# Graph attention on one core: a head's exponents go to its partitions through DRAM instead of through TensorE

### What does this kernel compute?

```python
# layer 0: 8 heads of 32 channels
q = (x @ Wq + bq).reshape(n, H, C); k = (x @ Wk + bk).reshape(n, H, C); v = (x @ Wv + bv).reshape(n, H, C)
alpha = jnp.einsum('ehc,ehc->eh', q[dst], k[src]) / jnp.sqrt(jnp.float32(C))
amax = jax.ops.segment_max(alpha, dst, num_segments=n)
ex = jnp.exp(alpha - amax[dst])
denom = jax.ops.segment_sum(ex, dst, num_segments=n)
msg = (v[src] * (ex / denom[dst])[:, :, None]).reshape(-1, H * C)
out = jax.ops.segment_sum(msg, dst, num_segments=n) + x @ Ws + bs
# layer 2: 4 heads of 64 channels
Wh = (x @ W.T).reshape(n, H, C)
e = leaky_relu(einsum(Wh[src], att[:, :C]) + einsum(Wh[dst], att[:, C:]))
# softmax of e over the edges of one dst as above, then elu(segment_sum(alpha * Wh[src]))
```

### What was edited?

`attention_pass` becomes `dot_pass`, for the first attention alone, and `gat_pass` is changed in the same way. The spread matmuls and `sel_T` go. SyncE stores the exponents of a chunk to a small DRAM buffer, waits until they have landed, and loads each head back, broadcast onto the 32 or 64 partitions of that head. In SyncE's order the spread of chunk c-4 stands behind the loads of chunk c. The steps of all engines are put into an order with more chunks in flight. In `gat_pass` every engine's steps, and in `dot_pass` SyncE's, are written out for all chunks instead of in a loop. The maxima scan takes its reset after the maximum, so that the two arguments of the exponential are `min(gap, 0)` and `min(-gap, 0)`; `bs` is added to the values' bias instead of to the result; a division is one instruction over two tiles instead of two.

```diff
+                def spread_heads(c, u, turn):
+                    sp.wait_ge(exped.sem, exped.at(c))
+                    sp.wait_ge(ran.sem, ran.at(c - NEAR))
+                    sp.dma_start(k.expo[u % NEAR][0:heads], expo[u % NEAR][:]).then_inc(aside[u].sem, 16)
+                    sp.wait_ge(aside[u].sem, aside[u].at(turn))
+                    for n in range(heads):
+                        at = slice(n % HPP * CPH, (n % HPP + 1) * CPH)
+                        sp.dma_start(
+                            spread[u % NEAR][at, n // HPP, :, :].rearrange("p s c -> p (s c)"),
+                            k.expo[u % NEAR][n].rearrange("s c -> (s c)").partition_broadcast(CPH)
+                        ).then_inc(spread_in[u].sem, 16)
+
+                written_out(SL, (0, load), (-4, spread_heads), (-6, load_put))
+                written_out(SL, (0, load), (-4, spread_heads))
...
-                def spread_half(c, u, h):
-                    at = slice(h * P, (h + 1) * P)
...
-                    pe.matmul(back_ps[0][:], sel_T[:, at], expo[u][:, 1, :], start=True, stop=True)
-                    pe.matmul(back_ps[1][:], sel_T[:, at], expo[u][:, 0, :], start=True, stop=True).then_inc(spread.sem, 1)
...
+                chunks(pe, SL, (0, turn_src), (-1, scores), (0, turn_dst), (-1, partial(values, half=0)),
+                       (-1, partial(values, half=1)), (-3, partial(turn_back, n=0)), (0, partial(ask, half=0)),
+                       (0, partial(key, half=0)), (0, partial(ask, half=1)), (0, partial(key, half=1)),
+                       (-3, partial(turn_back, n=1)), (-2, turn_denominators))
...
+                chunks(act, SL, (0, copy_src), (0, copy_dst), (-1, partial(copy_value, half=0)),
+                       (-1, partial(copy_value, half=1)), (0, partial(copy_query, half=0)), (0, partial(copy_query, half=1)),
+                       (-1, exponentials))
...
-                    dve.tensor_tensor(part[:, h, :], back_ps[0][:], value[u][:, h, :], ALU.mult).then_inc(parted.sem, 1)
+                    dve.tensor_tensor(part[:, h, :], spread[now][:, h, 1, :], value[now][:, h, :], ALU.mult
+                                      ).then_inc(parted.sem, 1)
...
+                chunks(dve, SL, (-4, partial(divide, n=1)), (-1, exponents), (-3, invert), (-2, denominators),
+                       (-2, partial(numerators, h=0)), (-2, partial(numerators, h=1)), (-3, partial(divide, n=0)),
+                       (0, partial(multiply, half=0)), (0, partial(multiply, half=1)))
...
+def written_out(unroll, *step):
+
+    for g in range(NCH - min(offset for offset, _ in step)):
+        for offset, work in step:
+            if 0 <= g + offset < NCH:
+                work(g + offset, (g + offset) % unroll, (g + offset) // unroll)
...
 def gat_pass(nc, top, k, name, heads, table, out):
 
-    SL = 8
+    SL = 12
...
-                chunks(pool, SL, (0, gather), (-6, scatter))
+                written_out(SL, (0, gather), (-9, scatter))
...
-                chunks(pe, SL, (1, turn_src), (0, partial(spread_half, h=0)), (1, turn_dst), (0, turn_denominators),
-                       (0, partial(spread_half, h=1)), (1, front_scores), (0, turn_back), (1, project))
+                written_out(SL, (0, turn_src), (-1, partial(project, half=0)), (0, turn_dst), (-1, partial(project, half=1)),
+                            (-3, turn_back), (-2, turn_denominators), (0, front_scores))
...
-                chunks(dve, SL, (0, denominators), (0, partial(numerators, h=0)), (0, invert), (0, partial(numerators, h=1)),
-                       (1, exponents), (-3, reciprocals), (0, divide), (-3, shifts), (-1, raise_rows), (-1, lower_rows),
-                       (-1, statistics), (-1, aggregate))
+                written_out(SL, (-1, exponents), (-2, denominators), (-3, invert), (-2, partial(numerators, h=0)),
+                            (-2, partial(numerators, h=1)), (-3, divide), (-4, raise_rows), (-4, lower_rows),
+                            (-4, statistics), (-4, aggregate), (-5, reciprocals), (-5, shifts))
```

More of the change, by code:

```diff
@@ L963, in _, with dot_pass @@
                     act.wait_ge(stored[u].sem, stored[u].at((NCH - 1 - u) // SL))
-def attention_pass(nc, top, k, name, heads, src_table, src_what, dst_table, out, dot, scale, bias=None, put=False):
+def dot_pass(nc, top, k, name, heads, table, out, scale):
     SL = 4
@@ L973, in attention_pass @@
     CPH = C // heads
-    IDX_S, IDX_D = k.META_AT[src_what], k.META_AT["key"]
-    ALPHA = 0.2
-    NJ = 3
+    HPP = heads // H
+    IDX_S, IDX_D, PUT = k.META_AT["other"], k.META_AT["key"], k.META_AT["put"]
     with ExitStack() as ctx:
@@ L998, in attention_pass @@
[L998 to L1007, removed]
@@ L1029, in attention_pass @@
[L1029 to L1036, removed]
+        value = sb("value", [P, H, CH], slots=NEAR)
+        top_m = sb("max", [heads, CH + 1], slots=NEAR)
@@ new lines, in dot_pass @@
+        gap = sb1("gap", [heads, CH])
+        diff, expo = sb("diff", [heads, 2, CH], slots=NEAR), sb("expo", [heads, 2, CH], slots=NEAR)
+        spread = sb("spread", [P, H, 2, CH], slots=NEAR)
+        den, inv = sb("den", [heads, CH], slots=NEAR), sb("inv", [P, TPC, heads], slots=NEAR)
+        part, acc = sb1("part", [P, H, CH]), sb("acc", [P, H, CH], slots=NEAR)
+        sel, ones = sb1("sel", [P, H, heads]), sb1("ones", [P, H * heads])
+        value_bias = sb1("value_bias", [P, H])
+        turn_ps = ps("turn", [P, H, CH])
@@ new lines, in dot_pass @@
+        proj_ps = [ps(f"proj{n}", [P, CH]) for n in range(3)]
+        score_ps, den_ps, back_ps = ps("score_ps", [P, CH]), ps("den_ps", [P, CH]), ps("back", [P, 2, C])
+        T = lambda n, per=1, lead=SL: Tally(nc, f"{name}_{n}", per, lead)
+        loaded = [T(f"loaded{u}", 32, 0) for u in range(SL)]
+        put_in = [T(f"put_in{u}", 16, 0) for u in range(SL)]
+        got_src = [T(f"got_src{u}", 16 * TPC, 0) for u in range(SL)]
+        got_dst = [T(f"got_dst{u}", 16 * TPC, 0) for u in range(SL)]
@@ new lines, in dot_pass @@
+        spread_in = [T(f"spread_in{u}", 16 * heads, 0) for u in range(SL)]
+        aside = [T(f"aside{u}", 16, 0) for u in range(SL)]
+        sent = [T(f"sent{u}", 16 * TPC, 0) for u in range(SL)]
+        turned, in_T = T("turned", 2), T("in_T", 2)
+        asked, keyed, valued = T("asked", H), T("keyed", H), T("valued", H)
+        query_out, multiplied, value_out = T("query_out", H), T("multiplied", H), T("value_out", H)
+        scored, maxed, gapped, diffed, exped = T("scored"), T("maxed"), T("gapped"), T("diffed", 2), T("exped")
@@ L1043, in _, with fetch, gather @@
                 pool.wait_ge(setup[0], 1)
-                pool.affine_select(out=sel[:], in_=ones[:, 0:H * heads].rearrange("p (a b) -> p a b", a=H),
+                pool.affine_select(out=sel[:], in_=ones[:].rearrange("p (a b) -> p a b", a=H),
                                    compare_op=ALU.is_ge, fill=0.0, base=0, pattern=[[P, H], [-CPH, heads]],
                                    channel_multiplier=1).then_inc(setup[1], 1)
-                pool.affine_select(out=sel_T[:], in_=ones[:], compare_op=ALU.is_ge, fill=0.0, base=0,
-                                   pattern=[[1, C]], channel_multiplier=-CPH).then_inc(setup[1], 1)
-                pool.wait_ge(setup[1], 2)
+                pool.wait_ge(setup[1], 1)
                 pool.affine_select(out=sel[:], in_=sel[:], compare_op=ALU.is_ge, fill=0.0, base=CPH - 1,
                                    pattern=[[-P, H], [CPH, heads]], channel_multiplier=-1).then_inc(setup[2], 1)
[L1053 to L1058, removed]
+                last = pool.to_reg(N - 1)
+                def fetch(rows, at, column, got):
+                    for t in range(TPC):
+                        pool.indirect_dma_start(
+                            out=rows[:, t, :], out_offset=None, in_=table,
+                            in_offset=bass.IndirectOffsetOnAxis(ap=at[:, column + t:column + t + 1], axis=0),
+                            bounds_check=last, oob_is_err=False).then_inc(got.sem, 16)
+                def gather(c, u, turn):
                     pool.wait_ge(loaded[u].sem, loaded[u].at(turn))
@@ L1061, in chunk @@
                     pool.sem_inc(beat, 1)
[L1062 to L1068, removed]
+                    fetch(src_rows[u], meta[u], IDX_S, got_src[u])
+                    fetch(dst_rows[u], meta[u], IDX_D, got_dst[u])
                 def scatter(c, u, turn):
-                    pool.wait_ge(kept.sem, kept.at(c))
                     pool.wait_ge(put_in[u].sem, put_in[u].at(turn))
+                    pool.wait_ge(divided.sem, divided.at(c))
                     pool.sem_inc(beat, 1)
@@ L1075, in scatter, with load @@
                         pool.indirect_dma_start(
[L1076 to L1085, removed]
+                            out=out, out_offset=bass.IndirectOffsetOnAxis(ap=put[u][:, t:t + 1], axis=0),
```

(133 more changed lines are left out.)

428 lines of the change are left out of this document (97 added, 331 removed).

### What did one profiled run look like?

The page is one execution under the profiler, slowest core; times in us unless marked ns, Lnnn a source line. Parts: engine busy times, 40 slices in busy tenths (PEclk is TensorE's granted clock), DMA queues, the critical chain, the costliest instruction groups (busy, mean ns, idle before and its releaser), DMA issues. The chain is left out here.

```text
span 6676.9 us, 92207 instructions
## 1 busy us (share of the span) xinstructions
PE 5136.3 (77%) x21184; PEld 3207.7 (48%) x21184; DVE 4864.1 (73%) x11263; ACT 2892.7 (43%) x6180; POOL 3615.6 (54%) x3741
## 2 busy tenths in 40 slices
PE   7899828999998988656855777677777668999665
PEld 2444414444446877545744222233333257677555
DVE  8777755666665764596466999766666657999898
ACT  0688812222224763101300677455555522333577
POOL 0466616665550007676766777656666566777000
PEclk9999959999998999867977888888888889999777
DMA  8122212222227987676766788412222167676898
GB/s 314 36 41 40 41 45 78 74 74 73 72 63 260 363 311 217 194 200 185 228 200 201 292 296 297 173 55 70 68 67 69 59 187 217 221 230 223 295 335 301
DMA packets 573104, 1129.41 MB, mean 169 GB/s; under 512 B 167964, under 2 KB 390258, under 8 KB 572996
## 3 DMA queue, kind: packets, MB, share of 16 engines
q1 hardware_dynamic: 232476, 378.73, 19.5%
q10 hardware_dynamic: 186960, 436.48, 17.1%
q0 software_dynamic: 153568, 313.14, 15.8%
HBM read 710.82 MB, written 490.04 MB: 180 GB/s over the span
## 5 line engine op out<-in xcount | busy, mean ns | idle before, releaser
L1606 POOL DMA_INDIRECT node_g<-sums,node_idx x782 | 880.6, 1126 | 279.9 <-issue 233.2
L893 DVE TENSOR_TENSOR_SCAN hyp_acc<-hyp_keep,hyp_acc,hyp_turn 128x512 f32<-128x512 bf16 x392 | 480.0, 1266 | 379.9 <-PE hyp_turn L851 379.7
L832 POOL DMA_INDIRECT hyp_rows<-sums,hyp_meta x588 | 619.1, 1053 | 248.7 <-issue 165.3
L851 PE MATMUL hyp_turn<-ident,hyp_rows 128*128 128x128 f32 x1568 | 271.0, 329 | 376.1 <-DMA hyp_rows<-sums,hyp_meta 317.2
L832 POOL DMA_INDIRECT hyp_rows<-nodes,hyp_meta x196 | 195.6, 998 | 520.5 <-DMA hyp_keep<-keep_dst 463.2
L944 ACT ACTIVATE hyp_res<-hyp_row,hyp_meta 128x256 f32<-128x256 f32 x392 | 164.2, 470 | 701.0 <-PE hyp_row L864 701.0
L851 PEld LDWEIGHTS hyp_turn<-ident,hyp_rows 128*128 128x128 f32 x1568 | 216.1, 168 | 441.2 <-DMA hyp_rows<-sums,hyp_meta 306.3
L1717 ACT ACTIVATE node_res<-node_res,node_shift,node_rstd 128x256 f32<-128x256 f32 (+1 forms) x782 | 397.7, 587 | 67.6 <-DVE node_shift L1806 67.6
L1953 POOL DMA_INDIRECT nodes<-gat_dst_rows,gat_meta x196 | 246.0, 1255 | 306.4 <-ACT gat_dst_rows L2092 255.9
L864 PE MATMUL hyp_row<-w_W,hyp_acc 128*128 128x256 f32 x1568 | 362.0, 385 | 0.0
L1065 POOL DMA_INDIRECT att_src_rows<-in_x_dram,att_meta x196 | 208.5, 1064 | 261.6 <-PE att_turn L1129 115.3
(11 more groups left out here) (396 smaller groups left out, 14265.8 us busy)
## 6 DMA issues: line engine op xcount, KB each, us to landing
sums<-hyp_res ACTq DMA_DIRECT2D x196, 512.0 KB, 3.6
nodes<-node_res ACTq DMA_DIRECT2D x130, 768.0 KB
node_x<-nodes SPq DMA_DIRECT2D x130, 768.0 KB
delta<-fill_rows ACTq DMA_DIRECT2D x65, 768.0 KB
node_x<-in_x_dram SPq DMA_DIRECT2D x65, 768.0 KB
node_g<-delta SPq DMA_DIRECT2D x65, 768.0 KB
nodes<-node_twice ACTq DMA_DIRECT2D x65, 768.0 KB
rooted<-node_res ACTq DMA_DIRECT2D x65, 768.0 KB
```

Of the source, the lines that this page charges most:

```text
L832: pool.indirect_dma_start(out=rows[u][:, t, :], out_offset=None, in_=table, in_offset=bass.IndirectOffsetOnAxis(ap=meta[u][:, IDX + t:IDX ...
L851: ins = pe.transpose(turn_ps[u % WB][:, h, t * P:(t + 1) * P], rows[u][:, t, h * P:(h + 1) * P], k.ident[:])
L893: dve.tensor_tensor_scan(acc[u][:, h, :], keep[u][:], turn_ps[u % WB][:, h, :], acc[(u - 1) % SL][:, h, CH - 1:CH], ALU.mult, ALU.add).the ...
L1606: pool.indirect_dma_start(out=g_in[u][0:parts, j, :], out_offset=None, in_=sums, in_offset=bass.IndirectOffsetOnAxis(ap=idx[u][0:parts, j: ...
```

### How fast was the old version?

| | us |
|---|---|
| median of 3 runs | 6666.7 (6660.37 to 6681.4) |
| profiled execution, its own time | 6678.59 |
| its span | 6676.9 |
| TensorE busy | 5136.3 (77%) |
| VectorE busy | 4864.1 (73%) |
| GpSimd busy | 3615.6 (54%) |
| ScalarE busy | 2892.7 (43%) |

### Faster or slower?

The kernel now needs 5.7% less time.

The changed kernel takes 6291.5 us (median, 6280.97 to 6301.93), the kernel before 6669.3 us: a ratio of 0.9432, 95% interval 0.941 to 0.9455. That is 378 us less, inside the predicted range, at its lower end.

A forecast was written before the change was run, and what follows sets the result against it. It took TensorE to bound the first attention and TensorE's alternation with VectorE the second. 6667 - 167 (first) - 176 (second) + 45 (longer drains) = 6369 us; predicted 6370 us, range 6290 to 6490, chance of faster 0.89.

The forecast's parts named there:

- The first attention is limited by TensorE before: First attention, kernel before: TensorE is the limit, busy 564.30 of 600 us, 64 matmul records and 20.4 us a chunk.
- Taking out the spread saves 3.4 us a chunk of TensorE and leaves 17.0: First attention: eight fewer matmul records a chunk save 5.4 us at most, counted as 3.4, in all 167 us.
- GpSimd's floor lies just below, at 15.9 us, from its old issue lengths: First attention: GpSimd's twelve issues a chunk, 1.0 to 1.06 us each plus 0.3 us, need about 15.9 us.
- The second attention is held by the exchange between TensorE and VectorE: Second attention, kernel before: no engine full at 21.6 us a chunk; spread matmuls wait 119.5 us, VectorE 168.6 us.
- It goes to 18.0 us a chunk, by GpSimd's 17.2 plus imperfect overlap: Second attention: GpSimd needs 17.2 us a chunk, VectorE about 15; counted as 18.0, saving 3.6 a chunk, 176 us.
- The round trip costs nothing on the path: Exponent store and broadcast loads: 8 to 10 us, 3.4 us of DMA engines, off the path as sums run later.
- Deeper pipelines drain longer, 45 us in all: Ends of both attention stages: the deeper pipelines add 15 to 25 us each, 45 us in all.
- the forecast 343: Per-chunk savings over 49 chunks of both attentions: 167 us in the first and 176 us in the second.
- The strongest way to the other side, a round trip that is waited for: SyncE's queue: round trip over 1.5 periods delays sums and gathers, clock falls, about 23 us a chunk, 6870 us; slower 0.08.

### Why was the prediction right, and which of its terms were off?

The main cause of the gain is that the spread no longer stands between TensorE and VectorE: TensorE has eight matmul records a chunk less, and with the looser order neither engine waits for what the other does in the same round. In the first attention TensorE's pace went from 20.4 to 15.4 us a chunk (measured with GpSimd's scatters left out, which otherwise hold the stage); in the second, VectorE's wait for TensorE at its product fell from 168.6 to 7.9 us. The gain ends where GpSimd, whose issues the change made longer, has no time left.

Neither half gave the whole. With the spread matmuls left out and the old order kept the kernel took 6491.7 us, 175 of the 378 us; GpSimd's issues were lengthened there as well, to 1.18 and 1.25 us, and in the second attention they and their gaps filled 493 of 500 us. With the looser order, but the same matmul work put back on TensorE as idle work, it took 6392.0 us; the first attention then lasted 972.3 us, against 1041.6 before and 858.8 in the changed kernel. With the exponents sent through DRAM in the old order it took 8109.4 us. The looser order also came with loops written out, a cheaper form of the exponents' arguments and a bias added elsewhere; these were not tried apart, so what remains beyond the 175 us belongs to the group, not to the order alone.

**The first attention is limited by TensorE before.** Right: 564.30 of 600 us busy before, and the matmul work put back lengthened that stage by 114 us. But not by its work alone: the same 64 records a chunk took 20.4 us before and 18.9 us in the looser order.

**Taking out the spread saves 3.4 us a chunk of TensorE and leaves 17.0.** The matmul work is of the forecast size: with it put back TensorE, busy throughout, made a chunk in 18.9 us, and without it (and without scatters) in 15.4 us, so it is 3.5 us. What the forecast left out are the waits around it, another 1.5 us: TensorE alone needs 15.4 us a chunk, not 17.0. What was measured is 16.75 us in mid-stage, and the limit is no longer TensorE.

**GpSimd's floor lies just below, at 15.9 us, from its old issue lengths.** Right that it is near, wrong that it stays there. Its mean issue in the first attention went from 1.02 to 1.12 us, so twelve of them with 0.30 us between need 17.0 us, and that sets the stage. Without scatters the kernel took 6107.3 us, 184 us less. That the predicted 17.0 us came out nearly right is luck: two errors offset each other.

**The second attention is held by the exchange between TensorE and VectorE.** Borne out: with the spread's matmuls and handoffs left out and the order kept the stage fell from 1106.9 to 980.1 us, more than twice what the first attention gained that way, and it then stood at GpSimd's limit. With the matmul work put back in the looser order, without its handoffs, this stage did not lengthen at all.

**It goes to 18.0 us a chunk, by GpSimd's 17.2 plus imperfect overlap.** Right in the number, not in the reason. GpSimd's overlap is not imperfect, as it has no rest. Its issues are longer than forecast, 1.23 us on average (1.13 before), and twelve of them with their gaps are 18.4 us; the 18.0 us are the mean of a window that still has some of the quicker first rounds in it. The forecast had put the lengthening of the issues at nothing, in both attentions. Its cause is that the factor of VectorE's product and running sums moved from PSUM to SBUF: put back into PSUM, with the round trip left out, the kernel took 6179.8 us instead of 6282.5.

**The round trip costs nothing on the path.** Right: without it the kernel took 6282.5 us, against 6291.5. The predicted 8 to 10 us of latency were 9.5 us; its 3.4 us of DMA engine time a chunk were 25.0% of 16.75 us, 4.2 us, for all of SyncE's queue. The looser order is the condition: VectorE does other work meanwhile and waits 1.45 us at the end, which the kernel's time does not show.

**Deeper pipelines drain longer, 45 us in all.** Too much, and with the per-chunk gains it explains why the time came out 79 us below the forecast. From the last source transposes to the next stage it took 49.6 us before and 60.1 after in the first attention, 83.0 and 93.9 in the second: 21 us. And the start of each stage is quicker than its middle, since GpSimd has only eight gathers a chunk until the scatters set in 6 or 9 rounds later. Windows view of the changed kernel, second attention, its second 100 us and a later 100 us:

```profile
4160.00:4260.00 100.00, 77.93 (x295) 33.70 (x294) 96.80 (x183) 73.99 (x99) 80.04 (x66) 0.91 0.59 157
...
4460.00:4560.00 100.00, 67.55 (x234) 34.61 (x235) 78.57 (x146) 57.68 (x76) 80.48 (x65) 0.81 0.51 137
```

At 44 records a chunk that is 14.9 and 18.8 us a chunk. Averaged over the 48 steps from first to last source transposes the chunks went from 20.5 to 16.5 us and from 21.2 to 17.1 us, together 48 x 8.1 = 390 us instead of the forecast 343. With the 24 us of drain that did not come and 8 us outside the two stages, that is the difference.

**The strongest way to the other side, a round trip that is waited for.** It is real, but belongs to the old order: 29.6 and 41.8 us a chunk there, with the granted clock at 0.79 and 0.65, as the forecast said that it would fall. The second attention also has the queue that the forecast named: SyncE issued each store 23.7 us after its exponents were ready, behind a load that waited for scatters. In the changed kernel the store follows its exponents after 0.03 us, the sums come a round later, and nearly all of the round trip is hidden.

### What carries over to other kernels?

Moving a small broadcast off a full TensorE onto DMA pays when its 10 us or so of latency can be hidden behind a round of other work; change the order first, and count a round trip as free only with a full round between its two ends. After such a change the limit is likely to be an engine that looked idle: add the issue gaps (0.30 us each here) to GpSimd's busy time before calling it free. Look also at what stands ahead of a store on its queue: a load that waits for late scatters delayed each store by 23.7 us here. And where an operand of VectorE lies bears on how fast GpSimd issues DMAs: here the move from PSUM to SBUF, not the traffic, took back some 100 us.

### What did the runs show of the hardware?

VectorE instructions with two tensors in SBUF hold up GpSimd's DMA issues. With the factor of product and running sums in PSUM an issue took 1.05 and 1.06 us in the two attentions, with it in SBUF 1.13 and 1.18 us, all else alike but for one wait on TensorE and for the factor being one repeated column, and the kernel took 6179.8 against 6282.5 us. The Trainium skill, in "SBUF — State Buffer", section "SBUF: two separate sides", says that a VectorE instruction with two SBUF inputs takes a port pair that it shares with GpSimd, against a GpSimd instruction that reads SBUF, for its whole length. The trace agrees on what meets what: issues, which read their row numbers from SBUF, took 1.51 and 1.54 us on average where they overlapped a product or running sum with two SBUF inputs, and 1.14 and 1.04 us where the factor came from PSUM. They are some 0.5 us longer than the 1.00 and 1.07 us of the other issues, less than the 1.28 us of a scan, so that an issue is held for an instruction's whole length is not shown here.

The same section says that transfers and engines' own accesses do not contend in SBUF. The runs agree: 1 MB more of transfers a chunk, the DMA share going from 0.29 to 0.54, left VectorE's scan at 1.28 us and the kernel's time within 0.2%.

More TensorE work made the second attention faster. With eight more matmul records a chunk, that nobody waits for, the stage went from 920.9 to 894.9 us, the granted clock from 0.83 to 0.94 and a GpSimd issue from 1.23 to 1.18 us. The stage is limited by GpSimd, so its shorter issues account for it, twelve times 0.05 us and 49 chunks being 29 us. The issues that overlapped a product or a running sum took 1.37 us on average instead of 1.51, the others 1.09 instead of 1.13; why they did was not tried.
